# Splitting GpSimd's rests and copies of weights in a two-layer transformer block

### What is the reference?

```python
x = _layernorm(x + _L0_attn_ref(x, ...))   # 32 query heads, 8 key heads, rotary, causal
x = _layernorm(x + _L0_ffn_ref(x, ...))
x = _layernorm(x + _L1_attn_ref(x, ...))   # 16 heads, causal
x = _layernorm(x + _L1_ffn_ref(x, ...))    # top 2 of 8 experts + shared

def _L0_ffn_ref(...):
    x = fwht(x * SU_ug) / SCALE
    x_up = x @ W_up.T * (Wscale_ug[:INTER] * SCALE)
    x_gate = x @ W_gate.T * (Wscale_ug[INTER:] * SCALE)
    x = fwht(silu(x_gate) * x_up * SU_dp) / SCALE
    return x @ W_down.T * (Wscale_dp * SCALE)
```

### What does the change do?

In the first FFN each rest of expert weights is two instructions of 512 columns instead of one of 1024. The rest of the attention weights, one instruction of 2560 columns behind unit 2, becomes four of 640 columns behind units 2, 3, 4 and 5, and its semaphore is raised by the last; the small router rest moves from unit 3 to unit 5. In the second attention GpSimd's copies and rests of the remaining steps are two instructions each.

```diff
                 def rest_w2(n):
                     pool.wait_ge(w2_rounded, n + 1)
-                    pool.tensor_tensor(w2_of(1, n), w2_room(n), w2_of(0, n).bitcast(F32), ALU.subtract).then_inc(w2_split, 1)
+                    for at in (slice(0, W2_STEP // 2), slice(W2_STEP // 2, W2_STEP)):
+                        rest = pool.tensor_tensor(w2_of(1, n)[:, at], w2_room(n)[:, at], w2_of(0, n)[:, at].bitcast(F32), ALU.subtract)
+                    rest.then_inc(w2_split, 1)
...
-                    if u == 2:
+                    if 2 <= u < 6:
                         pool.wait_ge(a1_rounded, 1)
-                        pool.tensor_tensor(w_a1[1][:], a1_raw[:], w_a1[0][:].bitcast(F32),
-                                           ALU.subtract).then_inc(a1_split, 1)
-                    if u == 3:
-                        pool.wait_ge(a1_rounded, 2)
-                        pool.tensor_tensor(w_router2[1][:], router_raw[:], w_router2[0][:].bitcast(F32),
-                                           ALU.subtract).then_inc(a1_split, 1)
+                        at = slice((u - 2) * A1_COLS // 4, (u - 1) * A1_COLS // 4)
+                        rest = pool.tensor_tensor(w_a1[1][:, at], a1_raw[:, at], w_a1[0][:, at].bitcast(F32), ALU.subtract)
+                        if u == 5:
+                            rest.then_inc(a1_split, 1)
+                            pool.wait_ge(a1_rounded, 2)
+                            pool.tensor_tensor(w_router2[1][:], router_raw[:], w_router2[0][:].bitcast(F32),
+                                               ALU.subtract).then_inc(a1_split, 1)
...
-                    pool.tensor_copy(w2_of(0, n), w2_raw[:, n % W2_RING]).then_inc(w2_rounded, 1)
+                    for at in (slice(0, W2_STEP // 2), slice(W2_STEP // 2, W2_STEP)):
+                        copy = pool.tensor_copy(w2_of(0, n)[:, at], w2_raw[:, n % W2_RING, at])
+                    copy.then_inc(w2_rounded, 1)
                     pool.wait_ge(w2_rounded, n + 1)
-                    pool.tensor_tensor(w2_of(1, n), w2_raw[:, n % W2_RING], w2_of(0, n).bitcast(F32),
-                                       ALU.subtract).then_inc(w2_split, 1)
+                    for at in (slice(0, W2_STEP // 2), slice(W2_STEP // 2, W2_STEP)):
+                        rest = pool.tensor_tensor(w2_of(1, n)[:, at], w2_raw[:, n % W2_RING, at], w2_of(0, n)[:, at].bitcast(F32),
+                                                  ALU.subtract)
+                    rest.then_inc(w2_split, 1)
```

### Where does the old version spend its time?

How to read it: one execution, slowest core, us unless ns; L and a number is a source line. 1 busy time by engine, 2 the same in 40 slices (tenths; PEclk the granted TensorE clock), 3 DMA queues, 4 the chain that set the end, 5 groups by cost and what they waited for, 6 DMA issues and landing times. The chain is left out here.

```text
span 349.1 us, 6961 instructions; the slowest of 8 cores (346.2 to 349.1 us)
## 1 busy us (share of the span) xinstructions
PE 332.4 (95%) x2261; PEld 272.1 (78%) x2261; DVE 235.3 (67%) x730; ACT 211.6 (61%) x553; POOL 161.8 (46%) x209
## 2 busy tenths in 40 slices
PE   8969999999999999999999999899999899998993
PEld 3759788796977969778797877777998767758992
DVE  3488889798888979889753034274366788643984
ACT  3267978889788896978774201384434697812430
POOL 0634254367676667735120101039864896411431
PEclk9989999999999999999999999999999999999999
DMA  7279211011010010100000000300363023000000
GB/s 215 71 205 318 85 45 32 1 49 30 2 31 3 0 32 1 33 2 11 22 0 2 1 2 0 151 0 2 120 192 112 17 64 118 0 2 2 2 2 30
DMA packets 6515, 17.51 MB, mean 50 GB/s; under 512 B 1488, under 2 KB 2128, under 8 KB 6096
## 3 DMA queue, kind: packets, MB, share of 16 engines
q1 hardware_dynamic: 6480, 17.07, 16.2%
HBM read 16.81 MB, written 0.26 MB: 49 GB/s over the span
## 5 line engine op out<-in xcount | busy, mean ns | idle before, releaser
L523 ACT ACTIVATE a_probs<-bank,a_nmax 128x256 f32<-128x256 f32 (+3 forms) x128 | 66.9, 531 | 12.9 <-DVE a_nmax L616 10.5
L616 DVE CUSTOM_DVE_ANT_0 bank<-bank,mask_rows 128x256 f32<-128x256 f32 (+3 forms) x128 | 60.9, 509 | 11.3 <-PE bank L352 11.0
L352 PE MATMUL bank<-a_k_t,a_q_t 128*128 128x256 f32 (+2 forms) x256 | 62.1, 351 | 2.2 <-ACT a_probs L523 1.2
L531 ACT COPY a_probs_t<-bank 128x512 f32<-128x512 f32 x64 | 36.6, 589 | 24.6 <-PE bank L368 24.2
L368 PE MATMUL bank<-ident,a_probs 128*128 128x128 f32 x320 | 50.0, 276 | 0.0
L733 POOL TENSOR_TENSOR a_qk<-a_q_cos,a_q_sin 128x320 f32<-128x320 f32 x32 | 27.9, 872 | 39.5 <-DVE a_q_sin L607 39.3
L368 PEld LDWEIGHTS bank<-ident,a_probs 128*128 128x128 f32 x320 | 39.2, 142 | 4.9 <-ACT a_probs L523 1.3
L352 PEld LDWEIGHTS bank<-a_k_t,a_q_t 128*128 128x128 f32 x256 | 39.1, 192 | 5.0 <-issue 2.7
L317 PE MATMUL bank<-a_w_qkv,x_t 128*128 128x384 f32 x192 | 39.8, 346 | 0.9 <-issue 0.9
L388 PE MATMUL bank<-a_probs_t,a_v 128*64 128x512 f32 (+3 forms) x256 | 38.0, 439 | 0.7 <-ACT a_spread L535 0.7
L317 PEld LDWEIGHTS bank<-a_w_qkv,x_t 128*128 128x128 f32 x192 | 32.8, 190 | 2.2 <-issue 1.1
(11 more groups left out here) (165 smaller groups left out, 644.1 us busy)
## 6 DMA issues: line engine op xcount, KB each, us to landing
a_w_raw<-in_w_qkv SPq DMA_DIRECT2D x8, 384.0 KB, 4.4
w_raw<-in_w_experts SPq DMA_DIRECT2D x5, 512.0 KB, 3.6
a_ug_raw<-in_w_ug SPq DMA_DIRECT2D x8, 256.0 KB, 2.8
a_w_out<-in_w_o SPq DMA_DIRECT2D x1, 2048.0 KB, 12.5
raw_room<-in_w_experts SPq DMA_DIRECT2D x4, 512.0 KB, 4.6
down<-in_w_dp SPq DMA_DIRECT2D x1, 1024.0 KB, 6.8
raw_room<-in_w_qk SPq DMA_DIRECT2D x1, 1024.0 KB, 6.1
a_o_t<-in_x_cols SPq DMA_DIRECT2D x1, 512.0 KB, 4.1
```

Of the source, the lines that this page charges most:

```text
L352: mm = pe.matmul(s_bank[c][:, col:col + wide], q_t[:, h, t * P:(t + 1) * P], k_t[m][:, 0:wide], start=(m == 0 and (t, col) == tiles[0]), s ...
L523: e = act.activation(probs[:, h % 2, PROB_AT[t]:PROB_AT[t] + w], s_bank[c][:, col:col + w], ACT.Exp, bias=nmax[:, h % 2, s:s + 1], scale=- ...
L531: act.copy(probs_t[:, h, 512 * c:512 * (c + 1)], t_bank[c][:]).then_inc(taken[c], 1)
L616: m = dve.tensor_tensor_reduce(at, at, mask_rows[:, T - (t + 1) * P:], -1.0, -MASKED, ALU.add, ALU.min, nmax[:, h % 2, s:s + 1])
```

### How long did it take before?

| | |
|---|---|
| time, median of 3 runs (range) | 351.47 us (351.12 to 351.95) |
| the profiled execution: its time, span | 350.94 us, 349.1 us |
| busy share: TensorE, VectorE, ScalarE, GpSimd | 95%, 67%, 61%, 46% |
| chain that ended last: hidden-unit matmuls from 236.57 us | 48 in 11.34 us |
| loads of expert weights, steps 0 to 3, 512 KB each | 4.6 us to landing (median) |
| GpSimd rest, 1024 columns of expert weights | 2.395 us, four times in the first FFN |

### What happened to the run time?

Change in run time: +0.6%.

The changed kernel takes 353.42 us (median of 4 runs, 353.20 to 354.01), the kernel before on the same chip 351.30 us (351.02 to 351.95): ratio 1.006, 95% interval 1.0048 to 1.0072. It is 0.6% slower, 2.1 us. Here and in the experiments, medians leave out the four executions in which cores of one die had a lower granted clock and the time was 5 to 13% longer.

What follows compares the result with a forecast made beforehand. TensorE was taken to set the pace through the first FFN and to run full after the key rest, so delays stay. Delays of 1.4 and 0.2 us led to a forecast of 353.0 us, between 351.7 and 354.2.

Steps and rivals of the forecast that it cites:

- No gain from earlier rests of the hidden units: First FFN: hidden rests of units 3 and 4 start earlier, but no TensorE matmul waited for them; nothing credited.
- The end of the attention rest about 5 us later: GpSimd, first FFN: fourth quarter stands behind unit 5's rest, so the end moves from 242.59 to near 247.8 us.
- The first two loads landing 4 to 5 us after their start: Expert weights' first two steps: issued at 247.8 us, landing near 252 and 253 us; before, landed unseen by 249.33.
- The first norm's root about 0.6 us late: GpSimd's two rests end near 257.8 us, past the root's former 257.22 us: about 0.6 us on the chain.
- The fourth load delaying its rounding, the key rounding and the key rest: Second norm: fourth load starts some 2 us later, so these three slip; about 1.4 us in all.
- 0.2 us for the last rest of expert weights in two parts: GpSimd, ahead of the padding: the split rest adds 0.2 us more to the delay.
- Slack in the second attention: Second attention: the splits of GpSimd's copies and rests there have slack.
- The way to no slowdown: Loads land in under 3.5 us, root and key rest start almost as before: 351.7 us; within 0.2% given 0.22.

### Why was the prediction right in its direction and short in its size?

The main cause: with the attention weights' rest spread over units 2 to 5, the memory that it reads is freed 5.2 us later, so the first loads of expert weights start 6.9 instead of 12.1 us before the FFN's first output add. The first two no longer land before ScalarE comes to round them; the third and the fourth, which wait for the first two rests, come later as well, and rounding, rests and the two norm roots, which stand behind them in the engines' order, slip. With the rest in four parts as the only change, the kernel took 353.58 us (ratio 1.006), with no instruction cut and the loads merely held back 354.43 us (1.0086), and with all the change's cuts but the attention rest whole 351.19 us (0.9997).

(A rest is a matrix less its rounded part; here ScalarE makes the rounded parts and GpSimd the rests, each in a fixed order. The loads are four steps of expert weights of 512 KB. x_t is the normed and turned input of the second attention; the key rounding and the key rest are ScalarE's and VectorE's first instructions on its keys. Lags are counted from the add.)

- No gain from earlier rests of the hidden units: held. VectorE had waited 1.75 us for GpSimd ahead of one unit's product; that wait is gone, and TensorE's 48 last hidden matmuls, none of which had waited, take 11.80 us in its timeline, 11.91 before.
- The end of the attention rest about 5 us later: held, 5.2 us.
- The first two loads landing 4 to 5 us after their start, near 252 and 253 us: held in part. On the slowest core ScalarE could begin at 251.92 and 253.19 us, but this core ran 0.72 us behind the one that the forecast was read from, and its first load took only 3.4 us. Over the eight cores ScalarE began on the first 3.4 to 5.4 us after the start.
- The first norm's root about 0.6 us late, behind GpSimd's rests: right mechanism, one size for all cores. The forecast's start of the rests, 252.8 us, takes 4 us to landing; with the median of 4.6 us, which it names, the same sum gives 1.2 us. The root was 0.24 to 2.04 us late, 0.9 on the mean, and 0.25 on the slowest core.
- The fourth load delaying its rounding, the key rounding and the key rest, for the larger part of the loss: this step failed on the slowest core. There the key rest still followed the variance of the norm's second half at once (0.07 us), and the key rounding waited for TensorE, not for a load. What held the path was the third load, which the forecast leaves out: it started 1.7 us later, took 5.25 us where before it took 3.6, ScalarE rounds it ahead of x_t, and x_t was 1.70 us late, of 1.85 us lost in the stage. On core 0 the step did add something: the fourth step was rounded at 263.40 us, the key rest stood 0.75 us idle for the key rounding, and the last rest came 3.00 instead of 2.46 us after the second root. So too in the kernel with the loads merely held back: on its slowest core the fourth load took 6.08 us and the key rest stood 1.05 us idle.
- 0.2 us for the last rest of expert weights in two parts, ahead of GpSimd's zero fill of the padding in the values' tile: 0.15 us in the traces of all cores, with the attention rest whole; too small to be seen in the time.
- Slack in the second attention: held. All of GpSimd's copies and rests there were in two parts in the kernel of 351.19 us.
- The way to no slowdown, loads landing in under 3.5 us: the first load did take 3.4 us on the slowest core, and the root was only 0.25 us late; the third load's 5.25 us cost the time all the same.

The forecast's terms, 1.4 and 0.2 us over the 351.47 us then known, add up to 353.1 us, given as 353.0; measured were 353.42 us, 2.1 us over 351.30. The term that was too small was the delay of the loads on the norm chain. It was worked out for one core with typical landing times and without the third load, and the delay of the stage ranges from 0.7 to 2.6 us over the eight cores. That their mean, 1.57 us, is so near to the forecast is partly luck, as it came by another load on the slowest core; the time is that of the core on which a late start of the stage and a delay together are largest.

### What carries over to other kernels?

Before a long instruction is spread over later units, look at who waits for its last part: here not the next unit, but the reuse of the buffer that it reads, and through it a load. Count a load's slack from its start to the first instruction that needs it (here 6.7 us, of which 1.7 were free to give and 5.2 were not), and allow for the longest landing over the cores and not for the typical one. Count it for the later loads too, which wait for the room that the first ones leave. In an engine's fixed order a late load holds up all that stands behind its consumer, even what doesn't read it.

### What did the runs show of the hardware that was not expected?

VectorE's two-element tensor_scalar for the norm's variance takes 0.17 us on all cores before, and 0.43 us on core 5 of the changed kernel, 2.07 us on the slowest core with the loads held back. It ends as GpSimd's rest ends: 256.88 plus 2.07 is 258.95 us, and GpSimd's two whole rests end at 254.16 plus 4.76, 258.92 us. VectorE's add, which reads one operand from PSUM, and its batch statistics take 0.41 to 0.43 us beside the same rests. On core 0 of the changed kernel it ends at 256.24 plus 0.97, 257.21 us, which is the end of the third of four half rests that run from 253.39 to 258.42 (three quarters of 5.03 us, 257.16 us): a cut GpSimd instruction lets VectorE in between its parts, on cores 2 and 7 too. It cost nothing here, since the root behind it waits for the same rests in GpSimd's own order. The Trainium skill's page "SBUF — State Buffer", section "Who interferes with whom", says that VectorE in a two-port mode, which a tensor_scalar can enter, contends with GpSimd for a shared pair of ports, and that the one that issues first holds the pair for its whole instruction while the other fully blocks. The rows agree with it, 0.17 us alone and 2.07 us behind a rest; that this tensor_scalar runs in such a mode no run here shows.

Loads of one size, started alike, took different times on the eight cores: 3.4 to 5.4 us for the first. Behind 6.7 us of slack such differences showed nowhere before (the first product came 16.75 to 16.77 us after the add); without the slack it spread the cores by 1.9 us. Why they differ, no run here tells.
